# Causal attention in quads of key blocks: diagonal blocks of the later half first, two diagonal tiles in one PSUM bank

## What was changed

The order of the key blocks within a query tile changes, and a head has 34 quads in place of 36. In each query tile the four diagonal blocks of 512, 384, 256 and 128 queries become three tiles: 512 alone; 384 and 128 together in one bank (the 128 wide piece lies in columns 0 to 127, in front of the 384 wide one); 256 alone. The shared tile has one exponential over 512 columns and one mask over two blocks, while its score, maximum and value matmuls stay two each; the values of a quad are issued first pieces first, then second pieces. In the later half the diagonal tiles stand first (quads 0, 1 and 2, for all four columns alike), in the earlier half last (quads 31, 32 and 33 for all four). The side units are placed by a weight for each tile (256 plus its columns): 127 over the first 30 quads (120 tiles) and 6 over the last four. The two "turn" units follow 6 tiles behind their maxima in place of 8. In the last head the projection of the first feed-forward tile is issued behind quad 25 in place of 26, and the transposes of its normalised rows ahead of the last two quads' values in place of between them.

```diff
@@ -330,35 +331,57 @@
-NQ = CB * (NT + 1)
+NQ = CB * (NT + 1) - 2
+def later_quads(c):
+    return CB * (NT - c) - 1
 def tile_of(g, c):
-    later = CB * (NT - c)
-    return (0, NT - 1 - c, g) if g < later else (1, c, g - later)
-def first_column(j, kb):
-    return max(0, kb * P - j * TOK)
-def on_diagonal(j, kb):
-    return kb * P >= j * TOK
+    later = later_quads(c)
+    if g >= later:
+        half, j, n, first = 1, c, g - later, CB * c
+    else:
+        half, j, n, first = 0, NT - 1 - c, g, 0
+    own = [[(CB * j, 0, 0)], [(CB * j + 1, P, P), (CB * j + 3, 3 * P, 0)], [(CB * j + 2, 2 * P, 2 * P)]]
+    if first <= n < first + len(own):
+        return half, j, own[n - first]
+    return half, j, [(n if n < first else n - len(own), 0, 0)]
+def first_column(pieces):
+    return min(at for _, _, at in pieces)
+def masked_blocks(g, c):
+    _, j, pieces = tile_of(g, c)
+    return sum(kb >= CB * j for kb, _, _ in pieces)
+def opens(g, c):
+    return g == 0 or g == later_quads(c)
+def closes(g, c):
+    return g == NQ - 1 or g == later_quads(c) - 1
 TILES = CB * NQ
-DIAGONALS = NB
-LATER_QUADS = CB * NT
+DIAGONALS = 3 * NT
 STORES = 2 * CB
 COPIES = CB + 1
-PROJECT_AT = 26
+PROJECT_AT = 25
 NEWTON_STEPS = 3
-LATER = CB * CB * NT
+LATER = CB * later_quads(0)
 ORDER = (0, 2, 1, 3)
-MASKED = [sum(on_diagonal(*tile_of(n, c)[1:]) for n in range(g + 1) for c in range(CB)) for g in range(NQ)]
+MASKED = [sum(masked_blocks(n, c) > 0 for n in range(g + 1) for c in range(CB)) for g in range(NQ)]
+assert MASKED[-1] == DIAGONALS
 PSUM_SCORES, N_SCORES = 0, 4
 PSUM_SIDE, N_SIDE = 4, 3
 PSUM_BITS = 6
@@ -397,18 +420,28 @@
     return all(sb_ >= NB // 2 and t0 >= S // 2 for sb_, t0, _, _ in unit)
+QUAD_FIXED = 256
+TURN_BEHIND, TAIL = 6, 4
+def spread(units, quads):
+    ends = list(itertools.accumulate(QUAD_FIXED + max(TOK - first_column(tile_of(g, c)[2]) for c in range(CB))
+                                     for g in quads for _ in range(CB)))
+    return [(quads[0] * CB + next(at for at, end in enumerate(ends) if n * ends[-1] < end * len(units)), 0, unit)
+            for n, unit in enumerate(units)]
 def side_plan():
     low = max_units(1)
     high = sorted(max_units(0), key=lambda unit: not upper(unit))
     row = ([("max", 0, u) for u in low[HEAD_START:]] + [("max", 1, u) for u in high]
            + [("max", 1, u) for u in low[:HEAD_START]])
-    full = CB * (NQ - CB) - 1
-    plan = [(n if n < full else full + (n - full) * (TILES - full) // (len(row) - full), 0, unit)
-            for n, unit in enumerate(row)]
+    plan = spread(row[:-HEAD_START], range(NQ - TAIL)) + spread(row[-HEAD_START:], range(NQ - TAIL, NQ))
     done = [max(at for at, _, u in plan if u[1] == ahead and half_of(u) == half) for ahead, half in ((0, 1), (1, 0))]
-    plan.append((done[0] + 2 * CB, 1, ("turn", 0, 1)))
-    plan.append((done[1] + 2 * CB, 1, ("turn", 1, 0)))
+    plan.append((done[0] + TURN_BEHIND, 1, ("turn", 0, 1)))
+    plan.append((done[1] + TURN_BEHIND, 1, ("turn", 1, 0)))
     plan.sort(key=lambda x: x[:2])
     return plan
@@ -420,7 +453,7 @@
 SIDE = side_plan()
 NU = len(SIDE)
-assert TILES % N_PROBS == 0 and TILES % N_SCORES == 0
+assert TILES % N_SCORES == 0
 FIRST_UNITS = ([("max", 0, u) for u in max_units(1)[:HEAD_START // 2]]
@@ -620,16 +653,18 @@
                 def head(h, u):
                     for g in range(NQ):
                         for i, c in enumerate(ORDER):
-                            _, j, kb = tile_of(g, c)
-                            if not on_diagonal(j, kb):
+                            blocks = masked_blocks(g, c)
+                            if not blocks:
                                 continue
                             n = g * CB + i
                             hold(pool, probs_made, h * TILES + (n + 1), passed)
-                            c0 = first_column(j, kb)
-                            cols = probs[:, n % N_PROBS, c0:c0 + P]
+                            c0 = first_column(tile_of(g, c)[2])
+                            cols = probs[:, (h * TILES + n) % N_PROBS, c0:c0 + blocks * P].rearrange(
+                                "p (b n) -> p b n", n=P)
                             nc.gpsimd.affine_select(out=cols, in_=cols, compare_op=ALU.is_ge, fill=0.0, base=0,
-                                                    pattern=[[1, P]], channel_multiplier=-1).then_inc(masked, 1)
+                                                    pattern=[[0, blocks], [1, P]], channel_multiplier=-1
+                                                    ).then_inc(masked, 1)
                 chain = Chain(pool, constants, 0)
                 chain.link(pool.memset(row_max[:].bitcast(F32), 0.0))
@@ -651,17 +686,17 @@
                     for g in range(NQ):
                         for i, c in enumerate(ORDER):
                             n = g * CB + i
-                            c0 = first_column(*tile_of(g, c)[1:])
+                            c0 = first_column(tile_of(g, c)[2])
                             if i == 0:
                                 wait(act, values_made, h * NQ + (g - 2))
                                 if g == 1 and h > 0:
                                     copy_out(h - 1, 1, slice(0, P), NQ)
                                 for turned in range(CB):
-                                    if g == CB * (NT - turned) + 1:
+                                    if g == later_quads(turned) + 1:
                                         copy_out(h, 0, slice(turned * Q4, (turned + 1) * Q4), g - 1)
                             act.wait_ge(scores_made, h * TILES + (n + 1))
-                            nc.scalar.activation(probs[:, n % N_PROBS, c0:TOK],
+                            nc.scalar.activation(probs[:, (h * TILES + n) % N_PROBS, c0:TOK],
                                                  ps[:, PSUM_SCORES + n % N_SCORES, c0:TOK],
                                                  ACT.Exp, scale=SCALE).then_inc(probs_made, 1)
                 heads_written_out(head)
@@ -841,17 +876,22 @@
                             pe.wait_ge(v_done, NT * CB // 2 + CB // 2)
                         wait(pe, out_copied, h * COPIES)
                     for c in range(CB):
-                        if g == CB * (NT - c):
+                        if g == later_quads(c):
                             pe.wait_ge(out_copied, h * COPIES + (CB - c))
                     pe.wait_ge(probs_made, h * TILES + (g + 1) * CB)
-                    if any(on_diagonal(*tile_of(g, c)[1:]) for c in range(CB)):
+                    if any(masked_blocks(g, c) for c in range(CB)):
                         pe.wait_ge(masked, h * DIAGONALS + MASKED[g])
-                    for i, c in enumerate(ORDER):
-                        _, j, kb = tile_of(g, c)
-                        c0 = first_column(j, kb)
-                        mm = nc.tensor.matmul(ps[c * Q4:(c + 1) * Q4, PSUM_OUT, c0:TOK],
-                                              v_all[:, h * HV + kb * VW:h * HV + kb * VW + Q4], probs[:, (g * CB + i) % N_PROBS, c0:TOK],
-                                              start=(kb == 0), stop=(kb == (j + 1) * CB - 1), skip_group_check=True)
+                    for part in range(2):
+                        for i, c in enumerate(ORDER):
+                            pieces = tile_of(g, c)[2]
+                            if part >= len(pieces):
+                                continue
+                            kb, to, at = pieces[part]
+                            width = TOK - to
+                            mm = nc.tensor.matmul(ps[c * Q4:(c + 1) * Q4, PSUM_OUT, to:TOK],
+                                                  v_all[:, h * HV + kb * VW:h * HV + kb * VW + Q4],
+                                                  probs[:, (h * TILES + g * CB + i) % N_PROBS, at:at + width],
+                                                  start=opens(g, c), stop=closes(g, c), skip_group_check=True)
                     mm.then_inc(values_made, 1)
                 def head(h, u):
@@ -873,28 +913,32 @@
                                         seen.add(lower)
                             side(unit, group, h, side_index(h, m))
-                    def product(g, i):
+                    def product(g, i, piece=0):
                         n = g * CB + i
-                        _, j, kb = tile_of(g, ORDER[i])
-                        c0 = first_column(j, kb)
+                        _, j, pieces = tile_of(g, ORDER[i])
+                        kb, to, at = pieces[piece]
                         rows = slice(i % 2 * HP, (i % 2 + 1) * HP)
-                        wait(pe, probs_made, h * TILES + (n - N_SCORES + 1))
-                        nc.tensor.matmul(ps[:, PSUM_SCORES + n % N_SCORES, c0:TOK], k_st[rows, kb * P:(kb + 1) * P],
-                                         q_st[rows, j * TOK + c0:(j + 1) * TOK], start=True, stop=False)
+                        if piece == 0:
```

(31 more changed lines are left out.)

## The program it belongs to

```python
x = L0_attn_x                                     # (1, 4096, 256), 16 heads of 16
q, k, v = split_heads(layernorm(x) @ w + b)       # for w_q, w_k, w_v
scores = einsum('bhsd,bhtd->bhst', q, k) / sqrt(16)
scores = where(triu(ones((S, S)), k=1), -inf, scores)
x = x + layernorm(merge_heads(softmax(scores) @ v) @ w_o + b_o)
x = x + layernorm(ffn(layernorm(x)))              # ternary weights, 256 -> 1024 -> 1024 -> 1024 -> 256
```

## Baseline

| | before |
|---|---|
| median of 3 runs | 2412.17 us (2410.88 to 2412.65) |
| profiled execution, own time / span | 2409.9 / 2408.2 us |
| TensorE (PE) busy | 2368.2 us, 98% |
| VectorE (DVE) busy | 1908.0 us, 79% |
| ScalarE (ACT) busy | 1416.3 us, 59% |
| GpSimd (POOL) busy | 160.8 us, 7% |
| in the stretch 250 to 1450 us (heads only): PE / DVE / ACT | 1197.8 / 1079.3 / 896.3 of 1200 us |

### One profiled run, no edit

How to read it: one execution, slowest core, us unless ns; L and a number is a source line. 1 busy time by engine, 2 the same in 40 slices (tenths; PEclk the granted TensorE clock), 3 DMA queues, 4 the chain that set the end, 5 groups by cost and what they waited for, 6 DMA issues and landing times. The chain is left out here.

```text
span 2408.2 us, 41994 instructions
## 1 busy us (share of the span) xinstructions
PE 2368.2 (98%) x15170; PEld 1375.5 (57%) x15170; DVE 1908.0 (79%) x4349; ACT 1416.3 (59%) x2773; POOL 160.8 (7%) x539
## 2 busy tenths in 40 slices
PE   8899999999999999999999999999999999999998
PEld 5544444444444444444444444444588888888887
DVE  6699898898898988988989889898657657556653
ACT  2207777777777777777777777778624323333341
POOL 1000100101101001011010010110100000000000
PEclk9959999999999999999999999999999999999999
DMA  6767314134043141240431413402100011001000
GB/s 189 234 210 198 56 22 76 22 56 76 2 76 54 24 76 21 56 76 1 76 54 24 76 21 56 76 2 103 31 27 27 10 36 36 9 27 36 9 1 19
DMA packets 52478, 137.19 MB, mean 57 GB/s; under 512 B 13312, under 2 KB 28160, under 8 KB 43648
## 3 DMA queue, kind: packets, MB, share of 16 engines
q1 hardware_dynamic: 52272, 134.52, 24.3%
HBM read 72.86 MB, written 36.96 MB: 46 GB/s over the span
## 5 line engine op out<-in xcount | busy, mean ns | idle before, releaser
L691 DVE TENSOR_REDUCE a_part_max<-ps 128x1 f32<-128x512 f32 (+3 forms) x2176 | 1274.1, 637 | 143.2 <-PE ps L827 136.3
L664 ACT ACTIVATE a_probs<-ps 128x512 f32<-128x512 f32 (+3 forms) x2304 | 1112.9, 568 | 454.3 <-PE ps L892 451.6
L827 PE MATMUL ps<-k_stack,q_stack 64*128 64x512 f32 (+3 forms) x2304 | 882.1, 437 | 10.0 <-DMA qk_parts<-p_hi 7.3
L892 PE MATMUL ps<-a_row_max,a_ones 33*128 33x512 f32 (+3 forms) x2304 | 758.3, 401 | 0.0
L883 PE MATMUL ps<-q_stack,k_stack 64*128 64x512 f32 (+3 forms) x2304 | 743.5, 406 | 3.3 <-DMA a_row_max<-a_neg_rows 3.3
L883 PEld LDWEIGHTS ps<-q_stack,k_stack 64*128 64x128 f32 x2304 | 371.9, 186 | 481.0 <-ACT a_probs L664 442.1
L852 PE MATMUL ps<-a_probs,v_all 128*32 128x512 f32 (+2 forms) x4608 | 593.0, 569 | 0.2
L827 PEld LDWEIGHTS ps<-k_stack,q_stack 64*128 64x128 f32 x2304 | 420.9, 190 | 214.9 <-DVE a_part_max L691 151.0
L892 PEld LDWEIGHTS ps<-a_row_max,a_ones 33*128 33x128 f32 x2304 | 408.6, 185 | 20.1 <-issue 6.1
L1300 PE MATMUL ps<-q_stack,ffn_h 128*128 128x512 f32 x1024 | 400.7, 391 | 0.0
L1300 PE MATMUL ps<-k_stack,ffn_h 128*128 128x512 f32 x1024 | 398.7, 389 | 0.0
(11 more groups left out here) (105 smaller groups left out, 1263.9 us busy)
## 6 DMA issues: line engine op xcount, KB each, us to landing
k_stack<-qk_parts SPq DMA_DIRECT2D x120, 128.0 KB, 4.8
q_stack<-qk_parts SPq DMA_DIRECT2D x120, 128.0 KB, 6.0
q_stack<-q_stack SPq DMA_DIRECT2D x30, 512.0 KB, 4.2
k_stack<-k_stack SPq DMA_DIRECT2D x30, 512.0 KB, 6.6
qk_parts<-p_hi SPq DMA_DIRECT2D x8, 1024.0 KB, 4.4
qk_parts<-p_lo SPq DMA_DIRECT2D x8, 1024.0 KB, 7.4
ffn_h<-raw_h SPq DMA_DIRECT2D x2, 4096.0 KB, 15.2
p_xin<-in_x SPq DMA_DIRECT2D x8, 512.0 KB, 8.6
```

What stands on the lines that cost most here:

```text
L664: nc.scalar.activation(probs[:, n % N_PROBS, c0:TOK], ps[:, PSUM_SCORES + n % N_SCORES, c0:TOK], ACT.Exp, scale=SCALE).then_inc(probs_made, 1)
L691: last = nc.vector.tensor_reduce(part_max[:, sb_, t0 // TOK:t0 // TOK + 1], ps[:, bank, col:col + w - on], AX.X, ALU.max)
L827: mm = nc.tensor.matmul(ps[:, bank, col:col + w], q_st[rows, sb_ * P:(sb_ + 1) * P], k_st[rows, t0:t0 + w], start=True, stop=True)
L892: nc.tensor.matmul(ps[:, PSUM_SCORES + n % N_SCORES, c0:TOK], ones[low], row_max[low, half * 2 + j % 2, c0:TOK], start=False, stop=True).t ...
```

## Expected

The prediction took TensorE to bound the attention stage, busy 1197.8 of 1200 us. From 2412 us it took 24 us for value products and added 4 us given back: about 2392 us, range 2384 to 2404 us.

## Measured

About level: a run takes 0.19% more time than it did.

The changed kernel takes 2416.51 us (2414.53 to 2417.34) where the kernel before took 2412.09 us: a ratio of 1.0019, 95% interval 1.0013 to 1.0026. It became 4.4 us slower. The forecast was about 2392 us: 24 us saved, 4 us of them given back.

What follows compares the result with a forecast made beforehand.

Steps and rivals of the forecast that it cites:

- The value products: In each head's value groups, aligned diagonals save TensorE 1.3 to 1.7 us, 21 to 27 us over 16 heads.
- What is given back: In tiles carrying two side units, VectorE must keep up at about 95%; 4 us taken off the saving.
- VectorE's 90% busy: In the attention stage VectorE is at 90%; its idle time lies in narrow last quads, busy 5.9 of 10 us.
- The other side: Doubled side units without a free bank hold TensorE 0.3 us at eight places a head: about 2426 us; slower, 0.05.
- the saved exponentials and masks: In the attention stage, these savings are off the path; two-block masks have over a microsecond of slack.
- The end: At the end of the last head, the change was put at zero.

## Review

### Why the prediction was wrong

**The main cause.** The change takes two quads out of each head but none of the 133 side units. It puts 127 of them into 30 quads, so that seven quads of a head carry a fifth unit and one a sixth. (A unit is one product of q and k for the row maxima, which VectorE reduces.) Units go through three PSUM banks, and VectorE needs about 0.6 us to reduce and free one. Already with four units the last waits 0.3 us for a bank; each further one waits for one more reduction. Five full reductions take 3.08 us, more than the 2.71 us of a quad with four, and such quads take 3.31 us or more. With the full-width reductions in these quads cut to 128 of 512 columns (the maxima over the others left out) and everything else as changed, six of the eight took 2.8 us, and the kernel 2358.75 us in place of 2416.51. Moving units alone in the kernel before, so that seven places between the tiles held two or three, cost it 60 us (one timed run). Whether more than three banks would let the backlog run into the next quads was not run: all eight banks are in use.

**The value products: right.** The prediction said that the diagonal tiles of four query tiles, once aligned, save 1.3 to 1.7 us of value products a head. The value groups went from 37.06 to 35.39 us a head, 1.67 us, at the upper end. The shared groups of 384 and 128 columns took 1.07 us, no more than a full one. In the last head, where no units of a next head run, 2.8 us were gained, 1.4 of them in the value groups; where the rest comes from wasn't taken apart.

**What is given back: the step that failed.** The prediction took 4 us in all for doubled units and a VectorE at 95%. It came to about 3.5 to 3.8 us a head. The 3.5 is an estimate: it takes it that each head would have gained the 2.8 us of the last one, where 0.7 us were lost. The 3.8 is what a head fell by with the reductions short. Over 15 heads that is 52 to 58 us, against a saving, by the same two readings, of 42 to 47 us (2.8 us a head, or 3.1, by which a head with short reductions is below the kernel before). The mean was the wrong figure: VectorE's 90% busy seemed to leave room for one more unit in some quads, but a quad with four full units already has VectorE reducing for 2.48 of 2.72 us, only three banks carry work over, and TensorE issues all units of a quad in the 1.65 us between two value groups. The row that told it stood in the trace before: TensorE's weight load for a side unit waited 51.0 us for VectorE in 600 us, 175 times, never over 0.3 us, which is one wait in about four quads out of five (a quad takes 2.7 us). Where that wait recurs, there is no slack left for a further unit.

**The other side: the right mechanism at half its price.** Among the ways to end slower the prediction named doubled units that find no free bank, 0.3 us at eight places in each head, 2426 us, and gave slower a chance of 0.05. The places were eight. The price of most was 0.6 us, one whole reduction. The 38 us lost against 24 us gained of that case were 52 to 58 against 42 to 47: the saving too was larger than its value products. That 2426 us lies only 10 us from the measured time is luck, since both sides of the sum were far too small.

**The rest of it.** The prediction put the saved exponentials and masks off the path. No run tests that by itself; the loss at least doesn't lie in the new ones, since the kernel before with its own tiles and doubled units showed it too. The end, put at zero, gave 2.8 us back: behind the last value product 687.4 us passed in place of 690.2. The transposes for the feed-forward part now start 2.7 us ahead of that product's end, before 1.4 us; that they are the cause was argued only, no run puts them back. Some 2 us were lost ahead of the first value group (186.8 us in place of 184.7) and weren't followed up.

**Why not simply one unit for each tile.** Then all quads but one are free of a fifth unit, and the stretch of quads 3 to 33 fell from 89.2 to 85.7 us a head. But the next head's maxima are finished seven tiles later, its first product waits 2.3 us for the row maxima, TensorE then runs at half its clock for some 6 us, and the kernel took 2439.74 us. With fourteen units of the earlier half in place of six done one head ahead, that wait is gone and another comes, on the load of the next head's keys: 2399.52 us, 0.9944 of the kernel before (0.9927 to 0.9961). With the units placed otherwise the changed kernel is thus 0.6% faster than the kernel before. How much of that is due to the new order stays open, since the kernel before wasn't run with fourteen units done ahead; and how much is to be had at best stays open too.

### What to carry to other kernels

When a change removes rounds of a loop, count what rode in them: work that keeps its amount lands in the rounds that are left. Whether they can take it is read from the short wait that recurs in the rounds, and from the engine's busy time within one full round (2.48 of 2.72 us here), not from its mean busy share. Here a ring of three banks took three units of a round without a wait; the fourth waited 0.3 us, and each one more cost a whole reduction, 0.6 us.

### What the runs showed of the hardware

A wait costs TensorE more than its length. With one side unit for each tile it stood idle for 2.3 us at the boundary of two heads, and after it had resumed at 1067.9 us the granted clock was 0.78 on the mean of 1068 to 1070 us and 0.50, which is 1.2 GHz, from 1070 to about 1076; single matmuls of 512 columns went from 0.50 to as much as 0.79 us, and a group of value products from 1.07 to 1.91. The three quads at the boundary took 5.1 us more in all than in the changed kernel. The Trainium skill, "TensorE: Matmul & The Clock Gate", Part 1, says that a monitor sets the clock by how busy the array has been recently, and the trace agrees with it: the engine stood idle first, and the granted clock, still 1.00 on the mean of 1066 to 1068 us, fell behind the idle stretch. And a busy share hides such bounds: over 600 to 1200 us PE reads 594 of 600 us in the changed kernel, and 599 in the one before, while quads of 2.71 and of 3.31 us differ by the matmul of one side unit only.
